# A block of spectral attention and a mixture of experts: the last seven of 39 expert tiles with 128 rows in place of 256

### What is the reference?

```python
def unit_projection(x):
    f = jnp.fft.fft(x)
    return jnp.fft.ifft(f / (jnp.abs(f) + EPS)).real

def attn(x):                               # x: 4 x 1024 x 256
    query, keys, values = (unit_projection(x @ W.T + b) for W, b in (q, k, v))
    s = jnp.cumsum(bind(keys, values), axis=1)     # bind: product of spectra
    return unbind(s, query)

def ffn(x):                                # 4096 tokens
    gate = xf @ gate_w                     # 8 experts
    weights, sel = jax.lax.top_k(gate, k=2)
    weights = jax.nn.softmax(weights, axis=-1)
    h = swiglu(dense_1_w[e] @ x + dense_1_b[e])    # 256 -> 2 x 512, clipped
    y = dense_2_w[e] @ h + dense_2_b[e]            # 512 -> 256
    return sum over the two picked experts of weights * y

mod = (silu(c) @ wmod).reshape(4, 6, 1, -1)        # sa, ca, ga, sb, cb, gb
x = x + ga * attn(layernorm(x) * (1 + ca) + sa)
x = x + gb * ffn(layernorm(x) * (1 + cb) + sb)
```

### What does the change do?

The tiles stay 39. The first 32 have two columns of 128 slots each; the last seven have one. An expert puts as many of its pairs as fill whole tiles of 256 there, with an odd rest of at most 128 rows in one of the small tiles, so the slots are 71 columns of 128 in place of 78. The ranks of all pairs are made in one step, behind the totals, with a lift for those that go to a small tile. The words with the experts of the tiles are made behind the first gather indices. The low one-hot matrix is made in four parts, each ahead of the high part of the same pairs. The last nine tiles are written out, in place of three. Apart from that, the rows of block 0 are loaded second in place of third, the residual of block 0 is copied out behind the root of block 1, and the row split of the block before stands ahead of the first part of the last residual.

```diff
-MOE_TILES = PAIRS // MT + EXPERTS - 1
-SLOT_COLS = SUB * MOE_TILES
+BIG = PAIRS // MT
+SMALL = EXPERTS - 1
+MOE_TILES = BIG + SMALL
+SLOT_COLS = SUB * BIG + SMALL
+ROUNDS = BIG // XG
+def subs(t):
+    return SUB if t < BIG else 1
+def col_of(t):
+    return SUB * min(t, BIG) + max(t - BIG, 0)
+def moved(t, ring, first=0):
+    return 16 * sum(subs(i) for i in range(first + (t - first) % ring, t + 1, ring))
...
             sp.dma_start(wraw, wqkv).then_inc(wraw_in, 16)
+            sp.dma_start(x_sb[:, 0], x_blk[0]).then_inc(x_in[0], 16)
             sp.dma_start(wmod_sb[:, :, 0:2 * D], wmod[:, :, 0:2 * D]).then_inc(sca_in, 16)
-            sp.dma_start(x_sb[:, 0], x_blk[0]).then_inc(x_in[0], 16)
...
-            rank_early()
-            rank_late()
+            rank_totals()
+            rank_all()
...
-                        mm = pe.matmul(ps[:, GV + 2 * half + a, (f % 2) * MT:(f % 2 + 1) * MT], w,
-                                       xg_t[:, s, xa * KD + k, :],
+                        mm = pe.matmul(ps[:, GV + 2 * half + a, (f % 2) * MT:(f % 2) * MT + wide], w,
+                                       xg_t[:, s, xa * KD + k, 0:wide],
...
-                for u in range(SUB):
+                for u in range(parts):
...
-            with pe.Fori(1, SIX) as n:
+            with pe.Fori(1, ROUNDS) as n:
                 six_turns(n)
+            for t in range(XG * ROUNDS, MOE_TILES):
+                if t % XG == 0:
+                    e = experts(t // XG)
+                if t + 1 < MOE_TILES:
+                    up(t + 1, (t + 1) % 2, e[t % XG + 1], moved(t + 1, 2, 2), wide=P * subs(t + 1))
+                down(t, t % 2, e[t % XG], parts=subs(t))
...
             # ScalarE
-                    if c == 0 and t >= 2:
+                    if c == 0 and t >= 3:
                         residual(t - 2)
...
                     roots(1)
+                    residual(0)
...
+                if t >= 1:
+                    split_rows(t - 1)
                 if t == LAST:
                     last_residual(0)
-                if t >= 1:
-                    split_rows(t - 1)
...
             # VectorE
+            dve.wait_ge(rank_mm, 1)
+            counts = rot(("lo", NBLK, 3)).rearrange("p (e c) -> p e c", e=EXPERTS)
+            every = [P, EXPERTS, PCOLS]
+            done(V.tensor_tensor(lift, counts, from_e.unsqueeze(2).to_broadcast(every), ALU.is_ge))
+            done(V.tensor_tensor(lift, lift, lift_e.unsqueeze(2).to_broadcast(every), ALU.mult))
+            done(V.tensor_tensor(lift, lift, counts, ALU.add))
...
             for q in range(PARTS):
+                low_hot(q * PC, (q + 1) * PC)
                 V.tensor_tensor(hi_hot[:, :, part], ramp_i[:, 0:SLOT_COLS, part],
...
             # GpSimd
-                    pool.wait_ge(scattered[1 - t % 2], 16 * SUB * ((t + 1) // 2))
+                    pool.wait_ge(scattered[1 - t % 2], moved(t - 1, 2))
...
-                for u in range(SUB):
+                for u in range(subs(t)):
                     scatter(t, u)
                 if t + XG < MOE_TILES:
-                    for u in range(SUB):
+                    for u in range(subs(t + XG)):
                         gather(t + XG, u)
```

More of the change, by code:

```diff
@@ L251, in adaln_moe_kernel @@
         rank_i = carve(2 * PCOLS).bitcast(I32).rearrange("p (a c) -> p a c", a=2)
-        rank_hi = carve(PCOLS)
         lo16 = carve(PCOLS // 2).bitcast(FP16)
         hi16 = carve(PCOLS // 2).bitcast(FP16)
-        offset = carve(PCOLS)
-        small = carve(6 * EXPERTS).rearrange("p (a e) -> p a e", e=EXPERTS)
+        small = carve(14 * EXPERTS).rearrange("p (a e) -> p a e", e=EXPERTS)
+        base_b = carve(EXPERTS // 2).bitcast(BF16)
+        odd_e, room = carve(SMALL), carve(1)
+        odd_at = carve(SMALL * EXPERTS).rearrange("p (i e) -> p i e", e=EXPERTS)
+        lift = lo_hot.rearrange("p i c -> p (i c)")[:, 0:2 * PCOLS * EXPERTS].bitcast(F32).rearrange(
+            "p (e c) -> p e c", e=EXPERTS)
         pcol1 = carve(2)
@@ L598, in inverse, with rank_totals, rank_all @@
                 mm.then_inc(idft_done, 1)
[L600 to L607, removed]
+            def rank_totals():
                 pe.wait_ge(late_ready, 1)
+                pe.wait_ge(row_ready, NBLK)
+                pe.matmul(rot(("row", LAST, 0))[:, 0:EXPERTS], tri_b[:, 1, :], ahead2[:, :, C2],
+                          start=True, stop=True).then_inc(late_mm, 1)
+            def rank_all():
                 pe.wait_ge(w_lo[1], 2 * NBLK + 2)
[L611 to L616, removed]
+                pe.wait_ge(base_ready, 1)
+                bank = rot(("lo", NBLK, 3)).rearrange("p (e c) -> p e c", e=EXPERTS)
+                for at, n, hot, before in ((0, C1, picked, ahead), (C1, C2, picked2, ahead2)):
+                    cols = bank[:, :, at:at + n]
+                    pe.matmul(cols, tri_b[:, 0, :], hot[:, :, 1:n + 1], start=True, stop=False)
+                    pe.matmul(cols, tri_b[:, 1, :], before[:, :, 0:n], start=False, stop=False)
+                    mm = pe.matmul(cols, tri_b[0:1, 1, :], base_b[0:1, :].unsqueeze(2).to_broadcast([1, EXPERTS, n]),
+                                   start=False, stop=True)
+                mm.then_inc(rank_mm, 1)
             def last_rows(h):
@@ L720, in first_rows, with up @@
                 mm.then_inc(first_tp, 1)
-            def up(t, s, e, rows, between=None):
-                if rows is None:
+            def up(t, s, e, landed, between=None, wide=MT):
+                if landed is None:
                     pe.wait_ge(first_x, t + 1)
                 else:
-                    pe.wait_ge(xgt[s], 16 * SUB * rows)
+                    pe.wait_ge(xgt[s], landed)
                 for half in range(2):
@@ L744, in up, with down @@
                         between()
-            def down(t, s, e):
+            def down(t, s, e, parts=SUB):
                 pe.wait_ge(hid_ready, t + 1)
-                if not isinstance(t, int) or t >= 2:
+                if not isinstance(t, int):
                     pe.wait_ge(y_ready, SUB * (t - 1))
-                for u in range(SUB):
+                elif t >= 2:
+                    pe.wait_ge(y_ready, col_of(t - 1))
+                for u in range(parts):
                     n = 0
@@ L771, in six_turns @@
                     t = XG * n + m
-                    up(t + 1, (m + 1) % 2, e[m + 1], None if first and m == 0 else 3 * n + (m + 1) // 2)
+                    up(t + 1, (m + 1) % 2, e[m + 1], None if first and m == 0 else 16 * SUB * (3 * n + (m + 1) // 2))
                     down(t, m % 2, e[m])
@@ L1066, in _, with gate_half @@
                 split_weights(n)
-            def gate_half(t, e, between=None):
+            def gate_half(t, e, between=None, wide=MT):
                 for half in range(2):
@@ L1075, in gate_half @@
                     for f in range(2):
-                        ins = nc.scalar.activation(gs[:, 2 * half + f, :], ps[:, 4 + 2 * half, f * MT:(f + 1) * MT],
+                        ins = nc.scalar.activation(gs[:, 2 * half + f, 0:wide], ps[:, 4 + 2 * half, f * MT:f * MT + wide],
                                                    ACT.Gelu_apprx_sigmoid, scale=1.0 / SUP,
@@ L1109, in _ @@
             six_turns(0)
-            with act.Fori(1, SIX) as n:
+            with act.Fori(1, ROUNDS) as n:
                 six_turns(n)
[L1112 to L1117, removed]
+            for t in range(XG * ROUNDS, MOE_TILES - 1):
+                if t % XG == 0:
+                    e = experts(t // XG)
+                gate_half(t + 1, e[t % XG + 1], wide=P * subs(t + 1))
+                high(t + 1, (t + 1) % 2, wide=P * subs(t + 1))
         @block.vector
@@ L1322, in picks @@
                                             hot.rearrange("p e c -> p (e c)"), 0.0, ALU.mult, ALU.add)
[L1324 to L1349, removed]
             def low_hot(first, last):
@@ L1436, in _ @@
             picks(C1, PCOLS, picked2, keep2, ahead2).then_inc(late_ready, 1)
-            early_ranks()
-            done(V.memset(pw_row, 0.0))
+            count, pairs, odd, pairs_f, odd_f, upto, odds, first, before, lift_e, from_e, at_e = (
+                small[:, i, :] for i in range(12))
+            dve.wait_ge(late_mm, 1)
+            done(V.tensor_scalar(count.bitcast(I32), rot(("row", LAST, 0))[:, 0:EXPERTS], float(P - 1), None, ALU.add))
+            done(V.tensor_scalar(pairs.bitcast(I32), count.bitcast(I32), 8, 1, ALU.logical_shift_right,
+                                 ALU.logical_shift_left),
+                 V.tensor_scalar(odd.bitcast(I32), count.bitcast(I32), 7, 1, ALU.logical_shift_right, ALU.bitwise_and))
+            done(V.tensor_copy(small[:, 3:5, :], small[:, 1:3, :].bitcast(I32)))
+            done(V.tensor_tensor_scan(upto, pairs_f, pairs_f, 0.0, ALU.add, ALU.bypass),
+                 V.tensor_tensor_scan(odds, odd_f, odd_f, 0.0, ALU.add, ALU.bypass))
```

(74 more changed lines are left out.)

88 lines of the change are left out of this document (39 added, 49 removed).

### What does the profiler show before the change?

How to read it: one execution, slowest core, us unless ns; L and a number is a source line. 1 busy time by engine, 2 the same in 40 slices (tenths; PEclk the granted TensorE clock), 3 DMA queues, 4 the chain that set the end, 5 groups by cost and what they waited for, 6 DMA issues and landing times.

```text
span 622.0 us, 13215 instructions
## 1 busy us (share of the span) xinstructions
PE 566.1 (91%) x4005; PEld 429.5 (69%) x4006; DVE 492.8 (79%) x1067; ACT 300.9 (48%) x497; POOL 318.5 (51%) x211
## 2 busy tenths in 40 slices
PE   5998999999999967459899999999999999999982
PEld 5444555655656534326788888888888888888871
DVE  1258879899999899897588888888888888888881
ACT  3677568789688762732433333333333333333320
POOL 0004031442414421002458888888888888888554
PEclk9799889899899886776899999999999999999996
DMA  9204273653645448533667777777777777777633
GB/s 316 95 18 170 68 202 102 202 144 115 199 102 170 119 129 308 175 29 95 157 101 138 137 137 137 138 134 132 128 137 134 135 133 134 135 131 130 95 35 35
DMA packets 86942, 82.93 MB, mean 133 GB/s; under 512 B 48628, under 2 KB 76276, under 8 KB 86648
## 3 DMA queue, kind: packets, MB, share of 16 engines
q0 software_dynamic: 18480, 34.51, 31.8%
q1 hardware_dynamic: 67128, 47.07, 26.8%
q10 hardware_dynamic: 1296, 0.87, 0.4%
HBM read 45.90 MB, written 23.15 MB: 111 GB/s over the span
## 4 chain that ended last, share of the span: by engine, by line
PE 67%; DVE 22%; issue 4%; ACT 3%; POOL 2%; DMA 1%; POOLq 0%; ACTq 0%; DVEq 0%
PE ps L738 32%; PE ps L757 16%; PE ps L496 7%; DVE region L1204 3%; PE ps L555 2%; POOL region L1617 1%; PE ps L651 1%; DVE region L1251 1%; DVE region L1168 1%; DVE region L1219 1%; PE ps L595 1%; PE ps L591 1%; DVE region L1388 1%; PE ps L434 1%; DVE region L1213 1%
## 5 line engine op out<-in xcount | busy, mean ns | idle before, releaser
L738 PE MATMUL ps<-region,w_sb 128*128 128x256 f16 x1872 | 212.4, 274 | 2.3 <-ACT region L983 2.3
L738 PEld LDWEIGHTS ps<-region,w_sb 128*128 x1872 | 183.6, 98 | 24.7 <-issue 2.5
L1647 POOL DMA_INDIRECT out_rows<-w_stage,region x78 | 149.6, 1918 | 44.5 <-DVE w_stage L1564 22.6
L1637 POOL DMA_INDIRECT region<-h_scratch,region x78 | 106.1, 1361 | 75.6 <-DVE region L1506 48.5
L1532 DVE TENSOR_SCALAR region<-ps,region 128x256 f32<-128x256 f32 x156 | 68.1, 479 | 57.4 <-PE ps L738 57.4
L757 PE MATMUL ps<-region 128*128 x936 | 110.2, 275 | 3.6 <-DVE region L1546 3.6
L757 PEld LDWEIGHTS ps<-region 128*128 128x128 f16 x936 | 92.1, 99 | 15.5 <-issue 4.2
L1088 ACT ACTIVATE region<-region 128x1024 f16<-128x1024 f32 x39 | 41.3, 1058 | 126.9 <-DVE region L1540 126.9
L1076 ACT ACTIVATE region<-ps,region 128x256 f32<-128x256 f32 x156 | 65.2, 470 | 72.4 <-PE ps L738 72.3
L496 PE MATMUL ps<-region 128*128 128x512 f32 x192 | 86.4, 607 | 4.0 <-ACT region L851 4.0
L1617 POOL TENSOR_TENSOR region<-region 128x512 f32<-128x512 f32 x30 | 37.3, 1267 | 91.9 <-DVE region L1231 91.9
(11 more groups left out here) (209 smaller groups left out, 686.5 us busy)
## 6 DMA issues: line engine op xcount, KB each, us to landing
w_stage<-in_w SPq DMA_DIRECT2D x20, 512.0 KB, 3.9
region<-in_x SPq DMA_DIRECT2D x8, 512.0 KB, 8.0
out_rows<-region SPq DMA_DIRECT2D x8, 512.0 KB, 3.1
h_scratch<-gb_bc SPq DMA_DIRECT2D x4, 1024.0 KB, 7.2
h_scratch<-region SPq DMA_DIRECT2D x8, 512.0 KB, 3.2
region<-region POOLq DMA_DIRECT2D x7, 512.0 KB, 5.6
region<-in_ramp SPq DMA_DIRECT2D x1, 2064.0 KB, 11.1
region<-in_w SPq DMA_DIRECT2D x4, 512.0 KB, 7.6
```

What stands on the lines that cost most here:

```text
L738: mm = pe.matmul(ps[:, GV + 2 * half + a, (f % 2) * MT:(f % 2 + 1) * MT], w, xg_t[:, s, xa * KD + k, :], start=(n == 0), stop=(n == 3 * KD ...
L1637: G.indirect_dma_start(out=xg_rows[:, t % XG, u, :], out_offset=None, in_=h_scratch, in_offset=bass.IndirectOffsetOnAxis(ap=gather_idx[:, ...
L1647: G.indirect_dma_start(out=out, out_offset=bass.IndirectOffsetOnAxis(ap=scatter_idx[:, at:at + 1], axis=0), in_=y_sb[:, t % 2, u, :], in_o ...
```

### How long did it take before?

| | before |
|---|---|
| median of 3 runs | 625.39 us |
| profiled execution, its own time | 623.77 us |
| span in the profile | 622.0 us |
| mean granted clock of TensorE | 0.937 |
| TensorE busy, share of the span | 566.1 us, 91% |
| VectorE busy | 492.8 us, 79% |
| ScalarE busy | 300.9 us, 48% |
| GpSimd busy | 318.5 us, 51% |
| `up` matmuls (L738), 1872 of 128x256 | 212.4 us |
| `down` matmuls (L757), 936 | 110.2 us |
| scatters (L1647), 78 | 149.6 us |
| gathers (L1637), 78 | 106.1 us |

### What was expected?

The prediction took TensorE to bound the expert stage. Its terms summed as 625.4 - 23 (small turns) - 4 (end) + 2 (scatter chain) + 1 (routing) = 601.4 us; it predicted 601 us, range 595 to 608.

### Did it help?

New time over old: 0.9635, so faster.

The change made the kernel 23 us faster: 602.12 us in the median of three runs (599.83 to 606.59) against 625.39 us; ratio 0.9635, 95% interval 0.9541 to 0.9728. The profiled execution took 599.83 us, its span is 597.8 us (622.0 before), 24.2 us less.

What follows compares the result with a forecast made beforehand.

Steps and rivals of the forecast that it cites:

- main cause: Expert stage: TensorE bounds the time, so half the rows in the last seven tiles take 23 us off.
- the small turn: Expert stage, tiles of half the rows: a turn of 4.6 us in place of 7.9, seven times 3.3 us off.
- routing: Routing step: longer rank work against a filled VectorE wait and moved words of the experts; net 1 us slower.
- the price of an `up`: Small tile on TensorE: 48 up matmuls of half the columns taken as 3.2 us, between 2.7 and 3.7 us.
- The scatter chain: Small tiles: each scatter waits for the landing before, some 4 to 5 us; takes back about 2 us.
- The end behind the last turn: After the last turn: 2 us off the wait and drop in clock, 2 us off for the second scatter.
- the growth of the rank work: Routing: rank work on PSUM, 0.84 us for 384 columns, becomes three passes over 512 with two TensorE exchanges.
- The earlier rows and residual: Attention part: worth nothing, since the first transpose waits for the setup by ScalarE too.

Runs made afterwards that it cites:

- the run with 2.60 us: Kernel after the change, but small tiles scatter into two side tensors with no wait for the tile before; 600.94 us, ratio 0.9612.

### Why was the prediction right, with two of its steps wrong?

The forecast was 601 us and the time is 602.12 us. Its direction, its main cause and the sum held. Of its terms, the small turn was priced too low and routing got the wrong sign, and these two errors cancelled each other.

- **The main cause held.** The kernel is faster because the last seven of 39 tiles are computed over 128 rows in place of 256 in a stage that TensorE bounds. With the same seven tiles gathered, placed and scattered as after the change, but computed over 256 columns, the kernel took 618.37 us against 602.12 us. Its turns were 7.86 us again, and the stretch from the `up` of tile 32 to the end was 68.1 us, against 52.4 us with half the width and 73.1 us before. Half the width gives 15.7 us, the shorter end behind the last turn 5.0 us.

- **The small turn was mis-sized.** I said 4.6 us, of which 3.2 us for the 48 `up` matmuls. The matmuls alone are quicker than that: 2.84 us, 59 ns each. But in the steady small turn they took 4.3 us, and the turn 5.65 us. The step that failed is the price of an `up`: it had no term for the addresses of the weights. The experts are read at run time, so each of the 32 weight tiles of an `up` has a register step of 46 ns for its address on TensorE's queue. Beside a matmul of 112 ns the step hides (an `up` of 256 columns took 5.40 us with 27 such steps in its window); beside one of 59 ns it is added, 2.84 + 32 x 0.046 = 4.31 us. With fixed experts in the small tiles, where the right choice of the weights is left out, all steps were gone and every small `up` took 2.84 us. The Trainium skill, in "TensorE: Matmul & The Clock Gate", section "Back-to-back issue gap", gives about 81 ns per matmul of 128 columns in a stream of weight loads and matmuls, and 56 ns for the isolated gap. The measured 59 ns in such a stream is near the second figure, and the measurement decides; the 90 ns (4.31 us / 48) with the address steps is beyond both. By the 81 ns the small `up` would have been 3.9 us, an estimate.

- **The scatter chain was there, and it weighs more than I gave it once TensorE is quick.** I took 2 us back for it, since one issue and landing is as long as a small turn. From one scatter to the next it is 4.4 to 5.1 us where only the landing is waited for: 1.55 to 1.95 us of issue and some 2.8 to 3.4 us until the landing is known. With fixed experts alone the kernel took 601.24 us: 2.84 us per `up`, and the time went into waits. With the scatters' wait alone taken away (the small tiles' rows going to two side tensors) it took 600.94 us, as TensorE's turns of 5.65 us held the end. With both it took 592.73 us. In the profiles the stretch from the first small `up` to the end was 52.4, 52.3, 52.1 and 45.6 us. So the two limits cover each other. With fixed experts the chain holds back 6.7 us (52.3 against 45.6); in the kernel as it was changed taking it away gives 0.3 us, or some 1.5 us if the last `down` had kept its clock, an estimate. The Trainium skill, in "DMA: Bandwidth & Descriptors", section "Anatomy of one DMA", puts about 2 us on setup and completion of a transfer that GpSimd issues, most of it the receipt of the write. The 2.8 to 3.4 us seen here from the end of an issue to the start of the next, for an adding scatter of 128 KB, are of that order and somewhat longer; what part of them the receipt takes no run here shows.

- **The end behind the last turn was 5 us shorter, part of it by chance.** I said 4 us for the wait, the drop in clock and the second scatter. With the small tiles computed over 256 columns but written out as one scatter of 128 rows each, the stretch was 5.0 us shorter than before. Of this, 1.6 us are the last `down`: 2.79 us at a granted clock of 1.00, after a wait of 2.76 us, in place of 4.42 us at 0.61 after 3.37 us. That part cannot be counted on. In three kernels with small tiles the last `down` of 12 matmuls took 2.54, 2.60 and 2.74 us, at granted clocks of 0.55, 0.53 and 0.50; after the change it took 1.48 us at 1.00. The wait ahead of it was 2.20 us both there and in the run with 2.60 us.

- **Routing came out on the other side.** I said 1 us slower: the rank work grows to three passes over 512 columns in one chain, and against this VectorE's wait of 1.48 us fills and the words with the experts move. From the last scan to the first gather the step got 1.8 us shorter. The step that failed is the growth of the rank work. The three passes did come, at about 0.69 us each, but two multiplications of 1.27 us together and a sum of 0.69 us went away, since TensorE now adds the first slot of the expert. All passes over 128 to 512 columns for the ranks took 4.02 us before (0.84 + 0.55 + 0.38 + 0.29 + 1.27 + 0.69) and 4.01 us after (0.68 + 0.69 + 0.69 + 0.86 + 0.40 + 0.69). From the scan to the slots' indices VectorE was busy for 21.1 us before and 20.5 us after, and idle for 2.55 and 1.55 us. The words with the experts, 1.3 us, moved behind the first gather, and the wait filled, both as I said. Before, TensorE placed a part in 2.2 us (64 matmuls in 8.74 us, granted clock 0.50) while VectorE made one in 1.6 us, so TensorE fell behind and VectorE waited 1.48 us at the end. With the low part between them VectorE takes 2.58 us per part, TensorE keeps up at 2.15 us, and the wait is 0.25 us. With the low parts made ahead of all others the wait was 1.75 us and the step 1.5 us longer.

- **The earlier rows and residual, said to be worth nothing:** the three changes in the attention part alone took 624.27 us against 624.22 us, ratio 0.999 (0.9968 to 1.0013). The reason given for the rows held too: the first transpose waited for ScalarE and started at 17.81 us before and 17.98 us after. What stands 1.2 us earlier in the profile after, at the end of the attention part, is not seen in the times.

Added up: for the small tiles, the scatter chain and the end I forecast 25 us off (23 + 4 - 2), for all else 1 us on, together 24 us off. The two profiles show 20.7 us off for the first and 3.5 us off for the second, together 24.2 us. Of the 3.5 us, 1.8 are routing, 1.2 stand ahead of it and 0.5 behind it. That the sum fits is luck: two errors of some 4 us with opposite signs.

### What carries over to other kernels?

When tiles are halved, what scaled with the tile halves, and what stands once per tile or per weight load does not: address steps on the queue, the landing of a scatter. Count both before the gain is worked out, and look whether they were hidden only behind long instructions. Where two chains of nearly the same pace run side by side, taking away one shows little or nothing; take away each and then both. Where work moves, look for the passes that the change takes away as well as for those that it brings.

### What did the runs show of the hardware?

- A stream of weight loads and fp16 matmuls of 128x128 by 128 columns ran at 59 ns per pair (48 in 2.84 us) at a granted clock of 1.00, the higher level, and at 112 ns with 256 columns (48 in 5.40 us).
- A register step for an address on TensorE's queue takes 46 ns. It was hidden while matmuls took 112 ns; the first two small `up` phases also escaped it (2.84 and 3.10 us), with 21 steps in place of 32 in the window of the first, as if the queue had run ahead during the wide tiles; no run tested this. From the third on it was paid in full, 4.3 us.
- The clock at the last `down` is not a fixed price: for 24 matmuls it took 4.42 us after a wait of 3.37 us (granted clock 0.61) and 2.79 us after 2.76 us (1.00), and for 12 matmuls after the same 2.20 us once 1.48 us (1.00) and once 2.60 us (0.53).
- A scatter of 128 rows that had to wait for the landing of the one before started 4.4 to 5.1 us after that one; 1.55 to 1.95 us of this is the issue.
- Executions of the same attention part reached the gate matmuls of block 6 at 252.55 to 257.16 us over seven profiles. Single profiles are no measure for 1 us there.
